# Gated cross-attention layer: key-side operand tile 1 filled by ScalarE, query groups stored in their own slots, SyncE's queue and the front in a new order

### Which function is being tuned?

```python
h = layernorm(x)
q, k, v = heads(h @ Wq + bq), heads(ctx @ Wk + bk), heads(ctx @ Wv + bv)
w = softmax(q @ k.T / sqrt(32))                     # 16 heads, 512 x 120
x = x + tanh(g_xattn) * ((w @ v) @ Wo + bo)
h = layernorm(x)
s = max(abs(h).max(-1), 1e-6) / 127                 # per token
x = x + tanh(g_ffn) * ((clip(round(h / s)) @ w8.T) * s * w_scale + w_bias)
```

### What does the change do?

1. `q_stack[1]`'s strip of maxima was a DMA broadcast from `q_stack[0]`; it is now a ScalarE copy of the whole strip, at the end of quarter 0. The copy into `q_stack[0]` is made in two halves, and TensorE waits for the half that it reads.
2. All four groups of batch b are cut and stored in step i: each right behind its bias on ScalarE (behind `copy_zt` in quarters 1 and 3), and on VectorE ahead of the maxima of the same group. Each group has a semaphore for its store. A group may be cut once the group before it has been stored. For batch 0, each group has a tile of its own.
3. SyncE's order is rewritten to match, and in the front GpSimd cuts the low parts of batch 0's q and of two key groups.

```diff
             def stack_q(n, j):
-                sp.wait_ge(q_stored, 16 * nth(n, DT, j))
+                sp.wait_ge(q_stored[j], stores_of(n, j))
...
-            def spread_max(n):
-                sp.wait_ge(max_copied, nth(n, 1))
-                if n > 0:
-                    sp.wait_ge(s_done, nth(n - 1, DT, 3))
-                top = q_stack[0][STRIPS[3], 0:1].bitcast(F32)
-                load(max_spread, q_stack[1][STRIPS[3]].bitcast(F32), top.broadcast_to([DH, ROWG, S]))
...
# SyncE, front
-            for j in range(DT):
-                store_k(0, j)
+            load_ctx(1)
+            load_x(2, 0)
+            store_k(0, 0)
+            store_k(0, 1)
             store_q(0, 0)
+            load_x(2, 1)
             stack_k(0, 0)
+            store_q(0, 1)
+            stack_q(0, 0)
+            store_k(0, 2)
+            store_k(0, 3)
+            stack_q(0, 1)
             stack_k(0, 1)
-            stack_q(0, 0)
-            load_x(2, 0)
-            load_x(2, 1)
-            load_ctx(1)
-            store_q(0, 1)
-            stack_q(0, 1)
             store_q(0, 2)
+            store_q(0, 3)
             load_x(2, 2)
+            stack_q(0, 2)
             load_x(2, 3)
+            store_q(1, 0)
...
# SyncE, step(i)
-                spread_max(i)
+                if i > 0:
+                    stack_q(i, 2)
                 if is_batch(e):
                     store(e, 0)
+                if i > 0 and is_batch(b):
+                    store_q(b, 0)
+                if i > 0:
+                    load_residual(i, 0)
+
+                stack_q(i, 3)
...
+                if is_batch(b):
+                    store_q(b, 1)
...
+                if is_batch(b):
+                    stack_q(b, 0)
                 if is_batch(k_of(i)):
                     store_k(k_of(i) // 2, 2 * (i % 2))
+                if is_batch(e):
+                    store(e, 2)
                 if is_batch(f + 1):
                     load_x(f + 1, 0)
...
+                    store_q(b, 2)
...
+                    store_q(b, 3)
                     stack_k(b, 1)
...
# TensorE
             def scores_by_key(i, j):
                 pe.wait_ge(q_stacked[j % 2], 48 * nth(i, 2, j // 2))
                 pe.wait_ge(k_stacked[j // 2], 48 * nth(i, 1))
-                if j == 0:
-                    pe.wait_ge(max_copied, nth(i, 1))
                 if j == 1:
-                    pe.wait_ge(max_spread, 16 * nth(i, 1))
+                    pe.wait_ge(max_spread, nth(i, 1))
                 for r in range(ROWG):
+                    if j == 0 and r % 2 == 0:
+                        pe.wait_ge(max_copied, nth(i, 2, r // 2))
...
# ScalarE
             def split_high(n, j):
                 act.wait_ge(q_ready, nth(n, DT, j))
-                if n > 0 or j > 0:
-                    act.wait_ge(q_stored, 16 * (nth(n, DT, j) - 1))
-                act.activation(q_parts[:, 0], q_of(n, j), ACT.Copy).then_inc(q_hi_done, 1)
+                if n == 0 and j == 1:
+                    act.wait_ge(wk_lo_done, CT)
+                if n == 1 and j == 0:
+                    act.wait_ge(q_stored[0], stores_of(0, 0))
+                elif n > 0:
+                    act.wait_ge(q_stored[(j - 1) % DT], stores_of(n - (j == 0), (j - 1) % DT))
+                act.activation(q_parts_of(n, j)[0], q_of(n, j), ACT.Copy).then_inc(q_hi_done, 1)
...
             def copy_max(n, bank):
                 act.wait_ge(max_turned, nth(n, 1))
-                act.activation(q_stack[0][STRIPS[3]], bank[STRIPS[3]].unsqueeze(1).broadcast_to([DH, ROWG, S]),
-                               ACT.Copy).then_inc(max_copied, 1)
+                for two in (slice(0, 2), slice(2, 4)):
+                    act.activation(q_stack[0][STRIPS[3], two], bank[STRIPS[3]].unsqueeze(1).broadcast_to([DH, 2, S]),
+                                   ACT.Copy).then_inc(max_copied, 1)
+
+            def spread_max(n):
+                act.wait_ge(max_copied, nth(n, 2, 1))
+                act.activation(q_stack[1][STRIPS[3]], q_stack[0][STRIPS[3]], ACT.Copy).then_inc(max_spread, 1)
...
# ScalarE, step(i), quarter 0
                     bias_q(b, 0, bank_b)
+                if is_batch(b):
+                    split_high(b, 0)
                 log_sums(i, 0)
                 invert_sums(i, 0)
+                spread_max(i)
                 if is_batch(e):
                     quant_round(e, 2)
                     quant_round(e, 3)
-                split_high(i, 3)
                 if keys_next:
                     bias_k(pair, 0, bank_b)
                     bias_k(pair, 1, bank_b)
...
# VectorE, step(i), the same in every quarter
                 if is_batch(b):
+                    split_low(b, 1)
                     maxima(b, 1)
                 normalise_o(i, 1)
...
# GpSimd, front
+            low_k0(0)
+            low_k0(1)
+            low_q0(0)
             x_rstds(1)
+            low_q0(1)
             for c in range(DT):
                 scale_x(1, c)
+            low_q0(2)
+            low_q0(3)
```

More of the change, by code:

```diff
@@ L143, in gated_layer @@
         q_done, q_ready = sem("q_done"), sem("q_ready")
-        q_hi_done, q_split, k_hi_done, k_split = sem("q_hi_done"), sem("q_split"), sem("k_hi_done"), sem("k_split")
-        q_stored, q_stacked = sem("q_stored"), [sem(f"q_stacked{i}") for i in range(2)]
+        q_hi_done, q0_split, q_split = sem("q_hi_done"), sem("q0_split"), sem("q_split")
+        k_hi_done, k0_split, k_split = sem("k_hi_done"), sem("k0_split"), sem("k_split")
+        q_stored, q_stacked = [sem(f"q_stored{j}") for j in range(DT)], [sem(f"q_stacked{i}") for i in range(2)]
         k_stored, k_stacked = [sem(f"k_stored{h}") for h in range(2)], [sem(f"k_stacked{h}") for h in range(2)]
@@ L193, in q_of, with stores_of, split_of, q_parts_of @@
             return u_tail[:, j - 1] if n == 0 and j >= 2 else q_sb[j % 2][:]
+        def stores_of(n, j):
+            return 16 * (n + 1 + (j == DT - 1))
+        def split_of(n, j):
+            return (q0_split, j + 1) if n == 0 else (q_split, nth(n - 1, DT, j))
+        def q_parts_of(n, j):
+            if n == 0 and j == DT - 1:
+                return o_hi1[:, 2], o_lo1[:, 2]
+            tile = q_parts if n > 0 or j == 0 else (o_hi1, o_lo1)[j - 1]
+            return tile[:, 0], tile[:, 1]
         def k_parts_of(pair, j):
@@ L262, in store_q @@
             def store_q(n, j):
-                sp.wait_ge(q_split, nth(n, DT, j))
+                sp.wait_ge(*split_of(n, j))
                 if n > 0:
                     sp.wait_ge(q_stacked[j % 2], 48 * nth(n - 1, 2, j // 2))
-                sp.dma_start(q_rows[j].rearrange("h p s -> p h s"), q_parts[:].bitcast(F32)).then_inc(q_stored, 16)
+                if n == 0 and j == DT - 1:
+                    for part, tile in enumerate(q_parts_of(n, j)):
+                        sp.dma_start(q_rows[j, part], tile.bitcast(F32)).then_inc(q_stored[j], 16)
+                else:
+                    both = q_parts if n > 0 or j == 0 else (o_hi1, o_lo1)[j - 1]
+                    sp.dma_start(q_rows[j].rearrange("h p s -> p h s"), both[:, 0:2].bitcast(F32)).then_inc(q_stored[j], 16)
             def stack_q(n, j):
-                sp.wait_ge(q_stored, 16 * nth(n, DT, j))
+                sp.wait_ge(q_stored[j], stores_of(n, j))
                 if n > 0 or j >= 2:
@@ L276, in store_k @@
             def store_k(pair, j):
-                sp.wait_ge(k_split, nth(pair, DT, j))
+                if pair == 0 and j < 2:
+                    sp.wait_ge(k0_split, j + 1)
+                else:
+                    sp.wait_ge(k_split, nth(pair, DT, j) - 2)
                 if pair > 1:
@@ L348, in step @@
                 e, b, n, f = i - 2, i + 1, i + 2, i + 3
-                spread_max(i)
+                if i > 0:
+                    stack_q(i, 2)
                 if is_batch(e):
                     store(e, 0)
+                if i > 0 and is_batch(b):
[3 more added lines that the diff above has]
+                stack_q(i, 3)
                 if is_batch(f):
                     load_x(f, 2)
-                if i > 0:
-                    store_q(i, 2)
-                stack_q(i, 2)
+                if is_batch(b):
+                    stack_k(b, 0)
                 if is_batch(e):
                     store(e, 1)
-                if i > 0:
-                    load_residual(i, 0)
-                store_q(i, 3)
+                if is_batch(b):
+                    store_q(b, 1)
                 if is_batch(f):
@@ L367, in step @@
                 if is_batch(b):
-                    stack_k(b, 0)
-                stack_q(i, 3)
+                    stack_q(b, 0)
+                if is_batch(k_of(i)):
+                    store_k(k_of(i) // 2, 2 * (i % 2))
                 if is_batch(e):
                     store(e, 2)
[L373 to L376, removed]
                 if is_batch(f + 1):
@@ L379, in step @@
                 if is_batch(b):
-                    stack_q(b, 0)
```

(61 more changed lines are left out.)

### What does the profiler show before the change?

The page is one execution under the profiler, slowest core; times in us unless marked ns, Lnnn a source line. Parts: engine busy times, 40 slices in busy tenths (PEclk is TensorE's granted clock), DMA queues, the critical chain, the costliest instruction groups (busy, mean ns, idle before and its releaser), DMA issues.

```text
span 893.0 us, 16283 instructions
## 1 busy us (share of the span) xinstructions
PE 805.5 (90%) x5890; PEld 547.8 (61%) x5890; DVE 586.9 (66%) x885; ACT 577.9 (65%) x812; POOL 525.2 (59%) x518
## 2 busy tenths in 40 slices
PE   8845869989898998989899898989989899999996
PEld 6633546657566665656666565666656567666554
DVE  5851466848477674847758484776748577776558
ACT  5542537757576775767567576757747676776685
POOL 4412426648474764847477484747739375755588
PEclk9877899999999998999999999999989999999999
DMA  8953788776877877687786758778775777676743
GB/s 307 291 157 85 208 237 228 209 202 183 268 202 217 237 220 219 174 260 215 225 234 199 212 171 264 226 206 251 213 214 171 236 225 210 204 205 182 195 127 109
DMA packets 121807, 187.40 MB, mean 210 GB/s; under 512 B 37888, under 2 KB 47488, under 8 KB 119680
## 3 DMA queue, kind: packets, MB, share of 16 engines
q1 hardware_dynamic: 121008, 185.51, 71.4%
q10 hardware_dynamic: 720, 0.86, 0.3%
HBM read 123.91 MB, written 58.22 MB: 204 GB/s over the span
## 4 chain that ended last, share of the span: by engine, by line
PE 48%; DMA 19%; DVE 12%; issue 8%; POOL 7%; SPq 3%; ACT 3%; ACTq 0%; DVEq 0%; POOLq 0%
PE bank_b L424 16%; DMA q_rows<-q_parts 15%; PE bank_a L424 8%; PE scores L479 5%; PE sum_ps L506 5%; DVE xt_lo L1179 4%; PE pv_ps L510 4%; PE scores L498 4%; SPq L219 2%; DMA q_stack<-q_stack 2%; PE bank_a L554 1%; PE bank_b L554 1%; DVE row_max L1189 1%; PE scores L424 1%; PE bank_a L529 1%
## 5 line engine op out<-in xcount | busy, mean ns | idle before, releaser
L1189 DVE TENSOR_REDUCE row_max<-scores 128x16 f32<-128x1920 f32 x64 | 138.0, 2156 | 166.1 <-PE scores L479 166.1
L1543 POOL TENSOR_TENSOR o_lo<-on,o_hi 128x512 fp32r<-128x512 f32 x48 | 67.3, 1402 | 210.8 <-ACT o_hi L878 210.8
L860 ACT ACTIVATE probs<-scores 120x2048 f32<-120x2048 f32 x64 | 120.0, 1876 | 32.8 <-PE scores L498 32.7
L834 ACT ACTIVATE q_parts<-q_sb 128x512 fp32r<-128x512 f32 x62 | 38.8, 626 | 137.2 <-DMA q_rows<-q_parts 136.7
L498 PE MATMUL scores<-q_stack,k_stack 128*120 128x512 f32 x256 | 75.2, 417 | 41.5 <-DMA q_stack<-q_stack 25.1
L424 PE MATMUL bank_b<-xt_hi,wq_hi 128*128 128x512 f32 x188 | 84.4, 449 | 27.9 <-ACT k_sb L818 16.3
L1509 POOL TENSOR_TENSOR xt<-xt,rstd_b 128x512 f32<-128x512 f32 x60 | 91.8, 1564 | 5.2 <-ACT rstd_b L1122 4.8
L479 PEld LDWEIGHTS scores<-k_sb,q_sb 32*128 32x128 f32 x1984 | 61.0, 186 | 52.0 <-issue 37.7
L1551 POOL TENSOR_TENSOR x<-x,gbias_r 128x512 f32<-128x512 f32 x64 | 82.5, 1292 | 12.7 <-ACT cen L884 11.7
L1539 POOL TENSOR_TENSOR x<-x,gbo_r 128x512 f32<-128x512 f32 x64 | 84.6, 1333 | 2.1 <-DMA x<-in_x 1.9
L498 PEld LDWEIGHTS scores<-q_stack,k_stack 128*120 128x120 f32 x256 | 45.4, 188 | 63.3 <-issue 51.1
(11 more groups left out here) (228 smaller groups left out, 1927.9 us busy)
## 6 DMA issues: line engine op xcount, KB each, us to landing
q_stack<-q_rows SPq DMA_DIRECT2D x192, 256.0 KB, 4.6
q_rows<-q_parts SPq DMA_DIRECT2D x64, 512.0 KB, 3.8
xt<-in_x_t SPq DMA_DIRECT2D x16, 1024.0 KB, 9.7
x<-in_x SPq DMA_DIRECT2D x64, 256.0 KB, 4.0
out_x<-x SPq DMA_DIRECT2D x61, 256.0 KB, 2.1
x_in<-in_x SPq DMA_DIRECT2D x60, 256.0 KB, 5.3
k_stack<-k_rows SPq DMA_DIRECT2D x96, 120.0 KB, 3.9
k_rows<-k_parts SPq DMA_DIRECT2D x28, 240.0 KB, 3.3
```

What stands on the lines that cost most here:

```text
L860: act.activation(probs[0:KEYS], scores[0:KEYS], ACT.Exp, scale=SCALE).then_inc(p_ready, 1)
L1189: dve.tensor_reduce(row_max[:].rearrange("p (t r) j -> p r t j", r=ROWG)[:, :, :, j], scores[:, :, 0:QT * KEYS].rearrange("p r (t k) -> p ...
```

### What were the times without the change?

| | |
|---|---|
| median of the runs | 891.92 us |
| profiled execution | 894.8 us, span 893.0 us |
| PE busy | 805.5 us (90%) |
| DVE, ACT, POOL busy | 586.9, 577.9, 525.2 us |
| mean granted clock of PE | 0.952 |
| DMA | 187.40 MB, mean 210 GB/s |
| PE idle in 0 to 84, 84 to 170, 170 to 830 us | 24.9, 15.2, 36.4 us |

### What happened to the run time?

The kernel now needs 8.3% less time.

The changed kernel took 817.9 us, the median of four runs (815.75 to 818.51), where the kernel before took 891.83 us in runs beside it. The ratio is 0.9166, with a 95% interval of 0.9112 to 0.922. The profiled execution spans 816.4 us, at a mean granted clock of 0.988 (0.952 before).

The account below looks back on a forecast made before the run. TensorE, busy 90% of the span, was taken as the bound. 892 - 37 (middle) - 25 (front) - 1 (halved copy, end) = 829 us, put at 831 us for some new queue wait; 8 times in 10 between 812 and 857 us.

Parts of the forecast that it names:

- the share taken off in the middle: Middle steps: 80% of 47 us counted, 37 us, because each group still waits for the store of the one before.
- the new waits in the front: Front: something else will end some 8 us of the same stretch, so 25 us of gain is counted.
- the reach of the broadcast: Front only: the DMA broadcast of the maxima holds TensorE up to 15.9 us in one wait, 25.1 us in eight.
- the undiscounted term: Middle steps: 27.8 us of TensorE's waits plus 19 us of lower clock, 47 us before the 80% was taken.
- The clock term: Middle steps: twelve matmuls after a wait take 4.53 us against 2.78 us; 1.75 us each, 19 us over 11 waits.
- the halved copy and the end: Copy into `q_stack[0]` made in halves, and the kernel's end: together perhaps 1 us of gain.
- the wait of 7.8 us: Front: one more TensorE wait, read as for a stacked group, 7.8 us, removed by ScalarE's copy and batch 0's own tiles.
- The way to slower: VectorE: late store holds low cut, maxima and TensorE; two 4 us stalls a step, about 945 us; slower chance 0.03.

### Why was the prediction right, and which terms of its sum were off?

The forecast was 831 us (812 to 857 us) and the kernel took 817.9 us, against 891.83 us before: direction and range held, and the gain was 74 us where 61 us were forecast. The mechanism held too, but the share taken off in the middle, the new waits in the front and the reach of the broadcast were sized wrong. Below, the front is the time up to the start of step 2 (its first key-side scores), and the middle is steps 2 to 12.

**The main cause.** TensorE's matmuls are the bound, and in two places they stood behind a DMA that had been issued into the burst of loads at a step's boundary (1 MB of `xt`, the residual, the context, the spread of rstd, the stacked q). One was the store of query group 2: ScalarE's cut of group 3 waited for it, and the bias of the keys and the copy of the values stood behind that cut. The other was the broadcast of the maxima. With only these two taken away from the kernel before (the cut moved behind the next exponentials, the broadcast replaced by a ScalarE copy), the ratio was 0.9222 (0.915 to 0.9294), against 0.9166 (0.9112 to 0.922) for the whole change. By the profiles that is 69 of the 75 us that the whole change saved up to the start of step 13 (the fastest execution of the two edits was profiled); by the ratios it is 93% of the gain. The Trainium skill, "DMA: Bandwidth & Descriptors", section "Queues, rings and completion order", says that each DMA engine takes the descriptors of a queue in the ring's order. The trace agrees: the store took 11.0 us to land with the broadcast ahead of it and 9.7 us without it (means of 11 steps).

**The middle: cause right, size too small.** The forecast took 27.8 us of waits in 11 steps and 1.75 us of lower clock after each, 47 us in all, and counted 80% of that, 37 us, because each cut still waits for the store before it. The 80% is the step that failed. Quarter 1 (the stretch from the scores of group 1 to those of group 2) fell from 15.11 to 10.86 us, which is 4.25 us a step and 46.8 us in 11 steps: the undiscounted term. In the middle the store of each group lands before the next cut comes, and not one wait of ScalarE for a store is left there among those that the trace names. Even where such waits are left they cost TensorE nothing: with only the cut moved and the broadcast replaced, ScalarE waits 52.2 us for stores in the same steps, and quarter 1 is just as short, 10.86 us. The clock term was taken from one step, but it came out: before, the twelve matmuls behind these waits took 48.8 us in the 11 steps, against 30.6 us at 2.78 us each, so 18.2 us were lost where 19 us were forecast.

Quarters 0 and 3 gave a further 0.31 and 0.27 us a step, 6.4 us in 11 steps, where the forecast had 1 us for the halved copy and the end. Quarter 0's part is not the halved copy's: with the copy of the maxima in one piece and the broadcast gone, quarter 0 fell from 13.15 to 12.71 us. The halved copy shows in TensorE's waits for it, 7.6 us in 16 over the whole span before and 0.6 us in two after, as a half takes 1.01 us where the whole took 1.88 us. The stretch from step 13 on is 1.6 us shorter. The whole middle gained 52.9 us: 32.3 us of idle time and 20.7 us of clock.

**What the forecast gave the broadcast was too little.** It was charged to the front only. Removed alone it was worth 17.7 us up to step 2, and 2.3 us in each middle step as well. Of the latter 0.44 us was in quarter 0, and 1.91 us in quarter 1, where TensorE does not wait for it at all. It lay ahead of group 2's store in the queue: with a broadcast that nobody reads put back in its place, quarter 1 rose again by 1.28 us. The store's mean landing rose by only 0.4 us with it (9.7 to 10.15 us), and TensorE's waits by 0.5 us a step. The other 0.7 us is the clock, which was low behind the wait in seven of 11 steps instead of three. So most of what a small delay costs here is the clock behind it. Why 0.6 us did not come back stays open. Since both parts of the change shorten the same wait, their gains overlap: 25.3 us for the copy alone and 33.4 us for the moved cut alone make 47.4 us together, not 58.7 us. The moved cut alone also fell short of the forecast's 37 us: it took the 27.8 us of waits away, but waits for the broadcast (6.3 us), for the exponentials (4.8 us) and for the copy of the maxima (4.1 us) stood there, 9 us more than before.

**The front: within 3 us, partly by luck.** 25 us were forecast, 22.1 us measured at the start of step 2. The forecast left some 8 us for new waits, and there were 15.7 us of them: 7.4, 3.2 and 1.4 us behind the maxima, and 3.7 us for the stacked q of the first group. Idle time fell by 18.3 us (40.1 to 21.8 us), and 3.8 us of higher clock, for which the forecast had no term, made up for a part. Putting the broadcast back into the changed kernel cost 18.6 us of this stretch, so it was the front's main wait too. The forecast also read the wait of 7.8 us as one for a stacked group; its row names no releaser ("issue"). The ScalarE copy does not remove it: with the two edits alone it is 9.7 us. In the changed kernel it is gone, but the waits behind the maxima stand there instead, and step 2 began at 145.8 us with the two edits alone and at 145.5 us with everything. So batch 0's own tiles and the front's new order together brought nothing there that the profiled executions show; no run separates them.

**The way to slower exists, but only in the front.** The forecast named it: the low cut stands ahead of the maxima on VectorE, so that a late store holds the maxima. This is the timeline of the changed kernel from 69 to 83 us.

```profile
69.10 0.38 SPq L284 DMA_DIRECT2D q_rows<-q_parts  x1
...
78.87 0.63 ACT L857 ACTIVATE q_parts<-q_sb 128x512 fp32r<-128x512 f32 x1 [8.30 <-DMA q_rows<-q_parts]
...
79.53 0.69 DVE L1232 TENSOR_TENSOR q_parts<-q_sb,q_parts 128x512 fp32r<-128x512 f32 x1 [11.01 <-ACT q_parts L857]
...
80.14 2.15 DVE L1221 TENSOR_REDUCE row_max<-scores 128x16 f32<-128x1920 f32 x1
...
82.35 1.21 PE L517 MATMUL scores<-q_stack,k_stack 128*120 128x512 f32 x2 [7.40 <-DVE row_max L1221]
```

The store takes 9.68 us to land on the chain, and the high cut, the low cut, the maxima and TensorE follow one after the other. It happens twice, in steps 0 and 1 (7.4 and 3.2 us). Turning the low cut and the maxima round took the 7.4 us wait away, but cost 0.8 us in each middle step, mostly because the cut then stood between the last maxima and their low part. The measured ratio was 0.9206 (0.9163 to 0.9248), no better.

**What stays open.** With the two edits alone a middle step takes 48.06 us, with everything 47.56 us. Its quarter 3 takes 14.06 us there and 13.45 us in the full change. The halved copy and the cuts' new places both act in that quarter, and no run separated them. TensorE's waits for the whole copy are 2.8 us in these 11 steps, 0.25 us a step, and are gone with the halves; by its waits alone the copy is less than half of the 0.6 us.

### What carries over to other kernels?

When a wait of TensorE is removed, count the whole wait and the clock that is lost behind it, and take a discount only for a new wait that you can place in time by the rows. Look at the clock behind the wait in several steps: here it was low in nine of 11. A DMA has a price for whatever is issued behind it in its queue, also in stages that never read what it brings: look at what waits for the next store in that queue before you call a broadcast free. And two fixes that shorten the same wait are not to be added up.

### What did the runs show of the hardware that was not expected?

A short wait cost TensorE some two thirds as much again in clock (18.2 us behind 27.8 us of waits). Of the 11 middle steps before, with a wait of 2.2 to 3.4 us in each, nine had a slow stretch behind it: twelve matmuls in 4.42 to 5.49 us, against 3.06 us in the other two; the 18.2 us are counted against 2.78 us, what twelve others took. With the ScalarE copy of the maxima alone the waits were 18.2 us in all instead of 27.8 us, and the slow stretches fell from nine to three. The granted clock was 0.63 in one of these three and 1.00 in one of the eight others, where 1.00 is full speed (2.4 GHz) and 0.63 lies between that and the half (1.2 GHz). The length of the wait alone does not tell which steps are slow: in that kernel a wait of 1.94 us had a slow stretch behind it and one of 2.57 us had none.

ScalarE's copy of 32 x 2048 elements from SBUF to SBUF took 1.91 us, and the one from PSUM 1.88 us. The DMA broadcast of the same 256 KB took 11.43 us from issue to landing behind the burst (in a step of the kernel with only the cut moved), and its stand-in of the same size, into DRAM, landed in 3.5 to 10.5 us (median 9.3 us) over the steps. In the kernel before, the broadcast itself took a median of 10.5 us in the middle steps, and 4.4 and 3.8 us in the last two, where SyncE issues no `xt`, context or rstd ahead of it. So most of the time came from what the queue held at that place, not from the bytes.

VectorE's low cut of q became slower without being changed: a median of 675 ns between 170 and 690 us before, and 1033 ns in the changed kernel, where it stands at another place in the step. No run isolates why. In the middle steps it cost nothing that the trace shows, as TensorE was idle for only 3.5 us there; still, a moved instruction cannot be priced by its old duration alone.
